# The scores of the first token tile ahead of the fold of the attention sums, and the fold's head products in two banks in turn

## What was changed

The first two score blocks (both halves of token tile 0) move on TensorE from the pipeline to the place in front of the fold, and VectorE's bias and maximum for them move with it: the first ahead of the fold, the second into it, between the scalings of pair 1 and pair 2. The scores keep banks 0 and 1; the head products use banks 6 and 7 in turn, so that pair s waits for the scaling of pair s-2, where before it waited for that of pair s-3. GpSimd's memset of a row of ones, so far between the fold and the first subtraction, goes behind its step 6.

```diff
 TensorE:
+            def score(n):
+                lt, half = divmod(n, 2)
+                if n >= 2:
+                    t.wait_ge(s_ad, n - 1)
+                for kc in range(C):
+                    wb = kc * 1024 + half * 512
+                    mm = t.matmul(pb[n % 2][:, 0:512], x2t(lt, kc), w1[:, wb:wb + 512],
+                                  start=(kc == 0), stop=(kc == C - 1))
+                mm.then_inc(s_mm, 1)
+            t.wait_ge(a_ev, 16)
+            t.wait_ge(y_ev, 14)
+            score(0)
+            score(1)
             t.wait_ge(y_ev, 16)
             for s in range(C + 2):
                 if s < C:
-                    nb = pb[(0, 1, 6)[s % 3]]
-                    if s == 2:
-                        t.wait_ge(a_ev, 15)
-                    if s >= 3:
-                        t.wait_ge(nt_ev, s - 2)
+                    nb = pb[6 + s % 2]
+                    if s >= 2:
+                        t.wait_ge(nt_ev, s - 1)
...
             for g in range(NSTEP):
-                n = g
-                if n < 32:
-                    lt, half = divmod(n, 2)
-                    if n == 0:
-                        t.wait_ge(a_ev, 16)
-                        t.wait_ge(nt_ev, 8)
...
+                if 2 <= g < 32:
+                    score(g)
 VectorE:
+            def top(n):
+                v.wait_ge(s_mm, n + 1)
+                if n == 0:
+                    v.wait_ge(b_ev, 1)
+                if n >= 3:
+                    v.wait_ge(eq_ex, n - 2)
+                v.tensor_add(subr(n), pb[n % 2][:, 0:512],
+                             bias[:, (n % 2) * 512:(n % 2) * 512 + 512]).then_inc(s_ad, 1)
+                v.wait_ge(s_ad, n + 1)
+                v.tensor_reduce(mxn(n), subr(n).rearrange("p (h f) -> p h f", h=8), AX.X,
+                                ALU.max, negate=True).then_inc(mx_rd, 1)
+            top(0)
             for s in range(C + 2):
+                if s == 2:
+                    top(1)
                 if s < C:
                     c = s
-                    nb = pb[(0, 1, 6)[s % 3]]
+                    nb = pb[6 + s % 2]
...
-                n = g
-                if n < 32:
...
+                if 2 <= g < 32:
+                    top(g)
 GpSimd:
-            g.wait_ge(n_mm, 8)
-            g.memset(w3[64:65, W3_H:W3_H + 2048], 1.0).then_inc(g_hone, 1)
-            g.wait_ge(g_hone, 1)
             for s in range(32 + S_LN):
...
+                if s == 6:
+                    g.wait_ge(n_mm, 8)
+                    g.wait_ge(phn, n + 1)
+                    g.memset(w3[64:65, W3_H:W3_H + 2048], 1.0).then_inc(g_hone, 1)
+                    g.wait_ge(g_hone, 1)
```

## The program it belongs to

```python
# x: [8, 2048, 1024], 16 heads of 64, 64 random features
q, k, v = x @ Wq.T + bq, x @ Wk.T + bk, x @ Wv.T + bv          # split into heads
alpha = softmax over (tokens, features) of (k @ W0 - 0.5*sum(k*k))
N = einsum('bhlf,bhld->bhfd', alpha, v);  D = alpha.sum(2)     # sums over the tokens
phi = softmax over features of (q @ W0)                        # the scores
out = (phi @ N) / (phi @ D + EPS)
x = layernorm(x + out @ Wo.T + bo)
# then one of 8 experts for each sequence, chosen by the mean and the second moment of x:
x = layernorm(x + x @ base_W.T + base_b + relu(x @ Wd + bd) @ Wu @ Wc.T + ...)
```

## The kernel as it stood

| what | before |
|---|---|
| time, median of 3 runs | 401.52 us (400.77 to 401.75) |
| the profiled execution: its time, and span of its slowest core (core 1) | 402.56 us, 400.6 us |
| spans of the 8 cores | 395.7 to 400.6 us |
| PE busy over the span | 364.4 us (91%) |
| DVE, ACT, POOL busy | 61%, 51%, 24% |
| chain that ended last | PE 83%, DVE 5%, DMA 3%, ACT 3% |

### One profiled run, no edit

The page is one execution under the profiler, slowest core; times in us unless marked ns, Lnnn a source line. Parts: engine busy times, 40 slices in busy tenths (PEclk is TensorE's granted clock), DMA queues, the critical chain, the costliest instruction groups (busy, mean ns, idle before and its releaser), DMA issues.

```text
span 400.6 us, 7038 instructions; the slowest of 8 cores (395.7 to 400.6 us)
## 1 busy us (share of the span) xinstructions
PE 364.4 (91%) x2223; PEld 186.0 (46%) x2223; DVE 245.2 (61%) x470; ACT 205.0 (51%) x372; POOL 95.4 (24%) x107
## 2 busy tenths in 40 slices
PE   0499999998999999989999999999999998879990
PEld 0055555553544546445555555555455543334440
DVE  0236778873021234786777788898967973077764
ACT  1035555551111113558687888878874401156765
POOL 8500000002000000147545546464530024000000
PEclk9999999998999999999999999999999999889996
DMA  7999999999999999999999999984000019124453
GB/s 97 161 165 173 166 164 167 169 171 165 162 121 119 108 114 105 110 112 110 115 107 109 113 113 115 102 123 91 2 2 0 2 13 206 46 105 175 194 209 159
DMA packets 9957, 47.66 MB, mean 119 GB/s; under 512 B 1473, under 2 KB 2113, under 8 KB 8514
## 3 DMA queue, kind: packets, MB, share of 16 engines
q0 software_dynamic: 6896, 38.61, 71.5%
q1 hardware_dynamic: 3026, 8.61, 5.5%
HBM read 75.33 MB, written 25.17 MB: 251 GB/s over the span
## 4 chain that ended last, share of the span: by engine, by line
PE 83%; DVE 5%; DMA 3%; ACT 3%; issue 2%; POOL 1%; ACTq 0%; DVEq 0%; POOLq 0%
PE pb L361 14%; PE pb L333 14%; PE pb L493 14%; PE pb L450 13%; PE pb L470 11%; DMA w<-wk 3%; PE pb L556 2%; PE pb L347 2%; PE pb L349 2%; PE pb L526 2%; PE pb L514 2%; PE pb L483 2%; PE pb L568 1%; DVE lnst L964 1%; PE pb L422 1%
## 5 line engine op out<-in xcount | busy, mean ns | idle before, releaser
L333 PE MATMUL pb<-xt,w 128*128 128x512 bf16 x256 | 64.8, 396 | 15.5 <-DMA xt<-xT 13.7
L450 PE MATMUL pb<-w,xt 128*128 128x512 bf16 x256 | 60.5, 386 | 2.6 <-ACT yt L705 2.6
L493 PE MATMUL pb<-gt,ekr 128*128 128x512 bf16 x256 | 60.5, 379 | 0.0
L470 PE MATMUL pb<-w,xt 128*128 128x512 bf16 x256 | 60.1, 379 | 0.0
L361 PE MATMUL pb<-ekr,xr 128*128 128x512 bf16 x256 | 58.7, 387 | 0.9 <-ACT ekr L616 0.9
L611 ACT ACTIVATE kring<-pb,smallsb 128x512 bf16<-128x512 f32 x32 | 22.0, 687 | 50.8 <-PE pb L333 50.8
L1019 POOL TENSOR_TENSOR ekr<-ekr,mx 128x512 f32<-128x512 f32 x32 | 33.3, 1041 | 55.8 <-DVE mx L865 55.7
L333 PEld LDWEIGHTS pb<-xt,w 128*128 128x128 bf16 x256 | 24.0, 100 | 42.2 <-issue 21.3
L450 PEld LDWEIGHTS pb<-w,xt 128*128 128x128 bf16 x256 | 25.1, 99 | 33.6 <-issue 5.4
L361 PEld LDWEIGHTS pb<-ekr,xr 128*128 128x128 bf16 x256 | 25.1, 100 | 30.1 <-issue 3.3
L1024 POOL TENSOR_TENSOR ekr<-ekr,kring 128x512 bf16<-128x512 bf16 x32 | 36.9, 1154 | 8.2 <-ACT kring L646 8.2
(11 more groups left out here) (146 smaller groups left out, 521.4 us busy)
## 6 DMA issues: line engine op xcount, KB each, us to landing
wcb<-wct POOLq DMA_DIRECT2D x4, 4096.0 KB, 118.5
out<-yt SPq DMA_DIRECT2D x16, 512.0 KB, 2.7
xr<-xtok POOLq DMA_DIRECT2D x4, 1024.0 KB, 53.3
xt<-xT POOLq DMA_DIRECT2D x3, 1024.0 KB, 33.1
w<-wk POOLq DMA_DIRECT2D x8, 256.0 KB, 17.5
w<-wq POOLq DMA_DIRECT2D x1, 2048.0 KB, 74.6
w<-wv POOLq DMA_DIRECT2D x1, 2048.0 KB, 86.7
w<-wo POOLq DMA_DIRECT2D x1, 2048.0 KB, 100.5
```

Of the source, the lines that this page charges most:

```text
L333: mm = t.matmul(pb[i % 2][:, 0:512], w1[:, c * 1024 + kc * 128:c * 1024 + kc * 128 + 128], xt[:, ltb * 4096 + kc * 512:ltb * 4096 + kc * 5 ...
L450: mm = t.matmul(bank[:, 0:512], x2t(lt, kc), w2[:, wb:wb + 512], start=(kc == 0), stop=(alone and kc == C - 1))
L470: mm = t.matmul(pb[n % 2][:, 0:512], x2t(lt, kc), w1[:, wb:wb + 512], start=(kc == 0), stop=(kc == C - 1))
L493: mm = t.matmul(pb[5 + half][:, 0:512], phi(2 * lt + c // 4)[:, (c % 4) * 128:(c % 4) * 128 + 128], gt[:, c * 1024 + half * 512:c * 1024 + ...
```

## Forecast, written ahead of the run

TensorE was taken to bound the kernel (91% busy), but VectorE its first pipeline steps. Fold 0.5 + 3.55 + 0.1 = 4.15 us later, less 2.9 us saved, gives 1.25 us, mostly kept: 401.5 + 1.1 = 402.6 us, range 400.4 to 403.9 us.

## On the chip

New time over old: 1.0056, so slower.

The changed kernel took 403.10 us (median of 5 executions, 402.86 to 405.94), the kernel before beside it 401.52 us. The ratio is 1.0056, with an interval from 1.0031 to 1.0081: slower by some 2.2 us; between the two medians lie 1.6 us.

The account below looks back on a forecast made before the run.

Parts of the forecast that it names:

- a sum of +1.1 us: Whole kernel: 401.5 + 1.1 = 402.6 us, most of the 1.25 us delay of score 3's top reaching the end.
- the mechanism that was forecast: First pipeline steps: fold ends 4.15 us later, VectorE saves 2.9 us behind it, so score 3's top comes 1.25 us later.
- The chances: Whole kernel's time: 0.18 for faster by over 0.3%, 0.42 for within 0.3%, 0.40 for slower by over 0.3%.
- The front wait: Ahead of score 0: TensorE stands idle some 0.5 us until the last copy of `w1` ends at 156.79 us.
- The 16 matmuls of the two scores: Ahead of the fold: TensorE makes 16 matmuls at 0.22 us, 3.55 us, and only then folds.
- The two-bank order should cost nearly nothing: In the fold: each pair's scaling ends before the pair after next; 0.1 us left from the second top's VectorE delay.
- Two tops saved: Behind the fold: VectorE is spared the tops of scores 0 and 1, from 169.64 to 172.53 us, 2.9 us.
- the top of score 3 was to be 1.25 us later: Behind the loss weights: 4.15 - 2.9 = 1.25 us later, and with it the fourth transposition, which had waited already.
- The 1.2 us of waits that the change could win: First pipeline steps: TensorE waits twice for exps, 1.2 us in all, 1.0 us before the first transposition; the only possible gain.
- Some tenths may be recovered: After the fourth transposition: TensorE nearly always busy, most of the 1.25 us reaches the end, some tenths perhaps recovered.
- The moved memset: GpSimd's memset in its new place: should be hidden, with no cost of its own in the sum.
- The strongest way to the other side: At score 3: VectorE arrives no later than TensorE needs, 1.2 us of waits go, only 0.5 us come in: 400.8 us.

## Looking back

### Why the prediction was right, and what it left out

The forecast was 402.6 us, slightly slower, by a sum of +1.1 us; measured were 403.1 us and a ratio of 1.0056, some 2.2 us (1.6 us between the medians). The direction held, and so did the mechanism that was forecast; it is worth 1.4 us. What the time shows beyond that is not clear of noise (the ratio's interval is 1.2 to 3.2 us), but the mean span of the cores rose by 2.7 us, and the rest of that comes from the end phase, which the sum did not hold. That 402.6 us lies so close to 403.1 us is in part luck: executions of the changed kernel alone differ by 3 us. The chances, too, were nearly even between a time within 0.3% (0.42) and a slower one (0.40).

The main cause, for 1.4 us on seven cores and 1.8 us on one: the two scores made ahead of the fold delay everything that VectorE does behind the fold by more than the two tops (bias and row maximum of a score block) taken from VectorE there give back. VectorE there works without a pause, over `dblk`, top 2 and the weights of the expert loss to top 3, and TensorE's fourth transposition waits for the exp behind top 3. VectorE's last copy of the fold came 4.34 us later, the two tops are worth 2.89 us, and top 3 and the fourth transposition came 1.44 us later. With the loss weights moved from step 2 to step 15 of the changed kernel and nothing else, the stretch from the start of the last copy of `w1` to the start of the last product with `gt` fell from 155.2 to 153.6 us, under the 153.8 us of the kernel before, and the ratio to the kernel before from 1.0056 to 1.0001. The same move in the kernel before, as a control, shortened the stretch by 0.7 us and not by 1.6 us.

The terms of the sum, one by one:

- The front wait, because score 0 needs the last copy of `w1`, was put at 0.5 us. The fold's place moved by 0.69 us for it: it had begun 0.44 us ahead of the copy's end, and the first score begins 0.25 us behind that end, which the sum left out. With that wait alone taken out, the stretch was 0.6 to 0.7 us shorter.
- The 16 matmuls of the two scores were put at 3.55 us and took 3.45 us.
- "The two-bank order should cost nearly nothing", with 0.1 us left in the fold: the fold took 0.20 us longer, and the two banks put alone into the kernel before made the stretch 0.2 us longer. Right in kind.
- Two tops saved, 2.9 us: measured 2.89 us.
- So the top of score 3 was to be 1.25 us later; it was 1.44 us later.
- The 1.2 us of waits that the change could win were read too low: behind the top of score 3 the denominator waited another 0.5 us, before as after.
- "Some tenths may be recovered" failed: the last product with `gt` was late by 1.4 us on seven cores and by 1.8 us on one. In the step-wise part TensorE was busy 99.0 of 100 us from 190 to 290 us in both kernels and had nothing to recover it with.
- The moved memset was to be hidden, and it was: no wait of TensorE names it, and nothing was lost between the fourth transposition and the last product with `gt`.
- The strongest way to the other side, that VectorE reaches score 3 in time, did not come about, since the loss weights stood in between. With them at step 15 it does come about: TensorE then waits 0.7 us behind top 2 and no more for top 3. So the stretch is 0.2 us shorter than before the change, where this way had been priced at 0.7 us of gain.

The step that was missing: the sum carried the delay to the end at par, as if the end phase behind the last product with `gt` took the same time whenever it starts. It does not. TensorE pauses there for 0.4 to 2.2 us at a time, and on some cores such a pause is followed by a stretch at half the clock, on others not. On core 7 the same 14 products behind the same pause of 1.03 us took 3.21 us before and 4.90 us after. Of the core executions (one core in one execution), 24 of 240 had a mean granted clock below 0.980 of full speed before and 23 of 40 after; such a one was 3.0 us longer in the mean than the others of the kernel before, and 2.5 us in the changed kernel. That the delay does this is shown from two sides. With 1.4 us of filler matmuls, whose results are overwritten, put into the middle of the kernel before, 51 of 88 core executions fell below 0.980; with 2.8 us of them it was 7 of 96. And the changed kernel with the loss weights moved away, which keeps all of the change but its delay, had 8 of 80.

In size it is less sure. The mean span of a core rose by 2.7 us with the change, of which 1.4 us are the delay in the middle. The shorter filler raised it by 2.2 us, its own 1.4 us and 0.8 us more, and the longer one by 3.0 us. So some 0.8 us of the mean go with the low clocks; the last 0.5 us of the change are not shown to (five executions, whose means differ by 0.8 us, one standard deviation). In the profiled execution that much came from another wait: on two cores TensorE stood 2.6 and 3.0 us in front of the second half of the expert's hidden product, until ScalarE had taken out the first half, where before the longest such wait was 1.3 us. On the slowest core, which makes the time, half the clock cost as much before as after (75.3 us busy in the end phase in both), and what the end phase took more, 2.1 us, was nearly all this wait (1.7 us). What lengthened it stays open. In the time itself, the shorter filler's ratio of 1.0046 (1.0018 to 1.0074) can't tell more than its own 1.4 us from noise.

What stays open is what sets the time at which a pause costs the clock. The Trainium skill, "TensorE: Matmul & The Clock Gate", Part 1, says that the window in which the chip judges TensorE's activity runs freely and is not reset when a kernel starts. The two outcomes behind the same pause agree with that. If the time of the drop had no relation to the kernel at all, though, a shift by a fixed time should not have moved the share from 24 of 240 to 51 of 88 and then to 7 of 96; in these runs the two were not independent, and why was not tried.

### What to carry to other kernels

Work that is moved ahead of a stage to shorten the stage behind it must be set against the engine that bounds the stage behind: here 4.3 us of delay bought 2.9 us of VectorE's time, and a side task of 2.5 us (the loss weights) that could as well stand 13 steps later turned the difference into a wait. Look for such a side task in the chain first; with it moved away in the kernel before, which needs no reordering, the ratio was 0.998 (0.9964 to 0.9997). And where a later phase has pauses on TensorE, a delay need not reach the end at par: compare the stretches of single cores, and the granted clock of all cores over many executions, ahead of any reading of a difference of half a per cent. Look at the slowest core by itself, too: what the cores lose in the mean need not be what makes the time.

### What the runs showed of the hardware that was not expected

- A pause of 1.03 us of TensorE was followed by half the clock in one execution and by the full clock in another. The cost was 1.69 us for 14 products (4.90 against 3.21 us).
- The mean span did not grow in step with the delay: the first 1.4 us of filler matmuls raised it by 2.2 us, the next 1.4 us by 0.8 us. The share of core executions below 0.980 rose from 21 of 152 to 51 of 88 and fell to 7 of 96.
- 0.53 us of idle time in the trace moved the next block by 0.69 us. The small matmuls ahead of it start 0.06 us apart and are drawn 0.22 us long, so that 0.16 us of the wait lie under the last of them; the start of a block is the better measure of a wait than the idle time printed beside it.
- ScalarE's first activation behind the expert's hidden product began 2.0 us after the product's start on one core and 5.8 us after it on another, of the same execution; TensorE waited 3.0 us for the second.
